# Decoder of two layers: memsets moved between engines and waits, semaphores cleared as a range, a different order in the ternary FFN and its neighbours, WKV decays in PSUM

## What was changed

It has six parts. (1) The semaphores of the first stage have consecutive numbers and are cleared by one instruction of SyncE on the range. (2) In the last group of Mamba, TensorE sums the last two quarters of states first and then multiplies the gated values by the output weight; the last transposes (`turn(3)`) come before four of the products. (3) Ten memsets ran on GpSimd behind retention's last norm: those of attention and BitNet now run there once `a_ready` is 2, at the start of retention; those of WKV go to VectorE, two behind the constants, one each ahead of the first two residual adds, and that of `a2` is dropped to one column. (4) In the ternary FFN the sum of squares of a tile is reduced beside the next tile's work, the residual comes one step later on VectorE, and for the last tile TensorE itself sums the squares against a column of ones ahead of the output product. (5) Of the BitNet comparisons, those of the second weight move from the FFN into attention, and the first comparison of the third weight moves one step earlier there. (6) In WKV `a2` and the result of the exponential of `ea` lie in PSUM, and GpSimd starts its subtractions when `a2` is done and not when the scan `o` is.

```diff
+    numbers = sorted(s.num for s in sems)
+    first, last = numbers[0], numbers[-1]
+    assert numbers == list(range(first, last + 1))
     with nc.Block() as block:
-        for i, engine in enumerate((block.sync, block.scalar, block.gpsimd, block.vector)):
-            @engine
-            def _(eng, mine=sems[i::4]):
-                for s in mine:
-                    eng.sem_clear(s)
+        @block.sync
+        def _(sp):
+            sp.sem_clear(range(first, last + 1))
...
                     pe.wait_ge(back_copied, k0 + 3)
-                    for q in (0, 1):
-                        for c in range(3):
-                            project(q, c)
                     sum_half(s0 + 2)
+                    sum_half(s0 + 3)
                     pe.wait_ge(scanned, SLOTS * NG)
-                    for q in (2, 3):
+                    for q in range(QT):
                         for c in range(2):
                             project(q, c)
-                    sum_half(s0 + 3)
-                    for q in (2, 3):
+                    turn(3, bank_p)
+                    for q in range(QT):
                         project(q, 2)
-                    turn(3, bank_p)
...
-    def pool(self, pool):
-
+    def pool(self, pool, clears):
+
+        pool.wait_ge(self.a_ready, 2)
+        for clear in clears:
+            clear(pool)
         pool.wait_ge(self.sh.const_ready, CONSTANTS)
-    def dve(self, dve):
+    def dve(self, dve, rwkv):
         nc, sc = self.nc, self.sc
...
         self.sh.constants(dve)
+        rwkv.clear_before()
         o_of = lambda q: self.sh.a[q // 2][:, q % 2 * DM:(q % 2 + 1) * DM]
...
                 q, par = add
+                rwkv.clear_beside(q)
...
-        def work(turn, hidden, output):
+        def work(turn, hidden, output, mean):
             if turn:
...
                         last.then_inc(self.h_ready, 1)
+            if mean and mean[0] < NT - 1:
+                q, par = mean
+
+                pe.wait_ge(self.sums_ready, q + 1)
+                if q:
+                    pe.wait_ge(self.ms_eps, q)
+                nc.tensor.matmul(b[0][:, q:q + 1], self.sums[:, par], self.sh.one[:], start=True, stop=True).then_inc(self.ms_ready, 1)
+                if q == 1:
+                    bit.quant_pe(pe, 1, a[0])
+            if output and output[0] == NT - 1:
+                q, par = output
+
+                pe.wait_ge(self.sq_ready, 2 * q + 2)
+                pe.wait_ge(self.xT_copied, NT)
+                for c in range(CH):
+                    last = nc.tensor.matmul(b[3][:, 0:1], self.sq[:, par, c * P:(c + 1) * P], self.sh.one[:], start=(c == 0), stop=(c == CH - 1))
+                last.then_inc(self.ms_ready, 1)
             if output:
...
                 last.then_inc(self.out_ready, 1)
-
-                pe.wait_ge(self.sums_ready, q + 1)
-                if q:
-                    pe.wait_ge(self.ms_eps, q)
-                last = nc.tensor.matmul(b[0][:, q:q + 1], self.sums[:, par], self.sh.one[:], start=True, stop=True)
-                last.then_inc(self.ms_ready, 1)
-                if q < 2:
-                    bit.quant_pe(pe, q, a[0])
-        skewed(pe, NT, 3, work)
+                if q == 0:
+                    bit.quant_pe(pe, 0, a[0])
+        skewed(pe, NT, 4, work)
...
                     nc.scalar.activation(self.sq[:, par, part], self.h2[:, par, part], ACT.Square).then_inc(self.sq_ready, 1)
-                if q < 2:
-                    bit.quant_act(act, q)
+                if q in (1, 2):
+                    bit.quant_act(act, q - 1)
         skewed(act, NT, 2, work)
...
-        def work(turn, square, output, norm):
+        def work(turn, square, sums, output, norm):
             if square:
...
                 q, par = output
+                column = b[0][:, q:q + 1] if q < NT - 1 else b[3][:, 0:1]
+
+                dve.wait_ge(self.ms_ready, q + 1)
+                nc.vector.tensor_scalar(self.ms[:, q:q + 1], column, 1.0 / HID, 2.0 ** -23, ALU.mult, ALU.add).then_inc(self.ms_eps, 1)
+            if sums and sums[0] < NT - 1:
+                q, par = sums
...
                 nc.vector.tensor_reduce(self.sums[:, par], self.sq[:, par].rearrange("p (c t) -> p t c", t=P), AX.X, ALU.add).then_inc(self.sums_ready, 1)
-            if output:
-                q, par = output
-                if q == 2:
-                    bit.quant_below(dve, 1)
-                if q == 3:
-                    bit.quant_above(dve, 1)
-
-                dve.wait_ge(self.ms_ready, q + 1)
-                nc.vector.tensor_scalar(self.ms[:, q:q + 1], b[0][:, q:q + 1], 1.0 / HID, 2.0 ** -23, ALU.mult, ALU.add).then_inc(self.ms_eps, 1)
             if norm:
...
             if output:
+                q, par = output
...
                 self.ln.stats(dve, q, self.ln.s[:, q, :], self.ln.summed, q + 1)
-                if q == 0:
-                    bit.quant_scale(dve, 0, a[0])
-                    bit.quant_below(dve, 0)
-                if q == 1:
-                    bit.quant_above(dve, 0)
-                    bit.quant_scale(dve, 1, a[0])
-        skewed(dve, NT, 4, work)
+            if sums and sums[0] == 0:
+                bit.quant_scale(dve, 0, a[0])
+                bit.quant_below(dve, 0)
+                bit.quant_above(dve, 0)
+            if output and output[0] == 2:
+                bit.quant_scale(dve, 1, a[0])
+        skewed(dve, NT, 5, work)
...
                 i, par = rot
+                if i == 2:
+                    bit.quant_below(dve, 1)
+                if i == 3:
+                    bit.quant_above(dve, 1)
...
                 i, par = sco
+                if i == NT - 1:
+                    bit.quant_below(dve, 2)
                 s3 = wide[par][:].rearrange("p (h s) -> p h s", s=SEQ)
...
                 if i == NT - 1:
-                    bit.quant_below(dve, 2)
                     bit.quant_above(dve, 2)
...
         self.kpad = sb("kpad", [P, HALVES, ROWS, PL])
-        self.a2, self.e2, self.ev2 = [sb(n, [P, HALVES, ROWS, PL]) for n in "a2 e2 ev2".split()]
+        self.a2 = [sh.pa[h][:, 0:ROWS * PL].rearrange("p (b t) -> p b t", t=PL) for h in range(HALVES)]
+        self.e2, self.ev2 = [sb(n, [P, HALVES, ROWS, PL]) for n in "e2 ev2".split()]
         self.o, self.pp, self.qq = [cut(HALVES, ROWS, PL) for _ in range(3)]
+        self.ex = [sh.b[h].rearrange("p (b t) -> p b t", t=SEQ) for h in range(HALVES)]
         self.uk, self.no, self.ea, self.eb, self.n1, self.n2, self.d1 = [cut(HALVES, ROWS, SEQ) for _ in range(7)]
...
...
-    def clear(self, pool):
-        nc = self.nc
-
-        for t, value in ((self.kpad, NEG), (self.a2, 0.0), (self.e2, 0.0), (self.ev2, 0.0), (self.wpad, 2 * NEG)):
-            nc.gpsimd.memset(t[:], value).then_inc(self.cleared, 1)
+    def clear(self, *pads):
+        for t, value in pads:
+            self.nc.vector.memset(t[:], value).then_inc(self.cleared, 1)
+
+    def clear_before(self):
+        self.clear((self.ev2, 0.0), (self.wpad, 2 * NEG))
+
+    def clear_beside(self, q):
+        if q == 0:
+            self.clear((self.kpad, NEG))
+        if q == 1:
+            self.clear((self.e2, 0.0))
...
         dve.wait_ge(self.loaded, 32)
-        dve.wait_ge(self.cleared, 5)
+        dve.wait_ge(self.cleared, 4)
         for k in range(KD):
             rows = slice(k * ROWS // KD, (k + 1) * ROWS // KD)
-            nc.vector.tensor_scalar(self.now(self.wpad[:])[:, rows], self.now(self.a2[:, 0])[:, rows], self.w[:, k:k + 1], None, ALU.add).then_inc(self.cleared, 1)
+            nc.vector.tensor_scalar(self.now(self.wpad[:])[:, rows], self.now(self.e2[:, 0])[:, rows], self.w[:, k:k + 1], None, ALU.add).then_inc(self.cleared, 1)
...
-        act.wait_ge(self.cleared, 7)
+        act.wait_ge(self.cleared, 6)
         act.wait_ge(self.loaded, 32)
...
-            for buf, ready, count in ((self.now(self.a2[:, h]), self.a2_sub, 2 * h + 2), (self.now(self.e2[:, h]), self.e2_sub, h + 1),
-                                      (self.ea[:, h], self.da_done, h + 1), (self.eb[:, h], self.db_done, h + 1)):
+            now_a, now_e = self.now(self.a2[h]), self.now(self.e2[:, h])
+            for dst, buf, ready, count in ((now_a, now_a, self.a2_sub, 2 * h + 2), (now_e, now_e, self.e2_sub, h + 1),
+                                           (self.ex[h], self.ea[:, h], self.da_done, h + 1), (self.eb[:, h], self.eb[:, h], self.db_done, h + 1)):
                 act.wait_ge(ready, count)
-                nc.scalar.activation(buf, buf, ACT.Exp).then_inc(self.exp_done, 1)
+                nc.scalar.activation(dst, buf, ACT.Exp).then_inc(self.exp_done, 1)
...
-                pool.wait_ge(self.o_done, h + 1)
+                pool.wait_ge(self.a2_sub, 2 * h + 2)
                 nc.gpsimd.tensor_tensor(now(self.e2[:, h]), now(self.kpad[:, h]), now(self.o[:, h]), ALU.subtract).then_inc(self.e2_sub, 1)
...
+                nc.vector.memset(self.a2[h][:, :, 0:1], 0.0).then_inc(self.pad_done, 1)
+
```

(27 more changed lines are left out.)

## What the kernel has to compute

```python
# x, ctx: [64, 64, 256] f32; every sub-layer is followed by x = layernorm(x + sublayer(x))
x = LN(x + mamba(x))                 # state-space scan, whole batch on every core
x = LN(x + retention(x, ctx, ctx))   # scores summed over the batch, 2 heads of 128
x = LN(x + ternary_ffn(x))
x = LN(x + attention(x))             # 16 query heads, 4 key/value heads, rope, causal
x = LN(x + wkv(w, u, k=x, v=ctx))
x = LN(x + bitnet_ffn(x))

def ternary_ffn(x):
    h = square(relu(x @ w1.T))                       # 256 -> 1024
    ms = mean(square(h), axis=-1, keepdims=True)
    return (h * rsqrt(ms + eps)) @ w2.T              # 1024 -> 256

def wkv_step(p, q, o, kt, vt):
    no = maximum(o, u + kt);  A = exp(o - no);       E = exp(u + kt - no)
    y = (A * p + E * vt) / (A * q + E)
    no2 = maximum(w + o, kt); A2 = exp(w + o - no2); E2 = exp(kt - no2)
    return A2 * p + E2 * vt, A2 * q + E2, no2

def quant_weight(w):                                 # bitnet_ffn, its three weights
    scale = mean(abs(w)) + 1e-5
    return clip(round(w / scale), -1, 1), scale
```

## Baseline

| | before |
|---|---|
| median of 3 runs | 1163.27 us (1156.9 to 1164.24) |
| profiled execution, its own time | 1156.43 us |
| span of its slowest core | 1154.6 us (cores 1147.3 to 1154.6) |
| busy TensorE / VectorE / ScalarE / GpSimd | 993.7 / 938.3 / 673.0 / 839.5 us |
| retention, 944.0 to 968.2 us | 24.2 us |
| ternary FFN, to the last tile's norm at 1011.4 us | 43.2 us |
| attention, to 1071.1 us | 59.7 us |
| WKV, to its last norm at 1109.1 us | 38.0 us |
| BitNet FFN, to the end | 45.5 us |

### One profiled run, no edit

The page is one execution under the profiler, slowest core; times in us unless marked ns, Lnnn a source line. Parts: engine busy times, 40 slices in busy tenths (PEclk is TensorE's granted clock), DMA queues, the critical chain, the costliest instruction groups (busy, mean ns, idle before and its releaser), DMA issues. The chain is left out here.

```text
span 1154.6 us, 17463 instructions; the slowest of 8 cores (1147.3 to 1154.6 us)
## 1 busy us (share of the span) xinstructions
PE 993.7 (86%) x6722; PEld 738.3 (64%) x6722; DVE 938.3 (81%) x982; ACT 673.0 (58%) x1110; POOL 839.5 (73%) x502
## 2 busy tenths in 40 slices
PE   4589989999998999899989999998998967867134
PEld 1256667767776877677777767776886845745012
DVE  3289889888989898999889989988988736747976
ACT  2675686578558855975687578558765313313223
POOL 0387799789978996999799879978998813221611
PEclk9789999999999999999999999999999978879556
DMA  5400150026001401230141015001600224100000
GB/s 136 147 1 1 29 183 1 1 72 186 1 17 59 147 1 38 92 92 1 38 120 64 1 39 182 2 19 38 196 12 1 66 81 135 37 1 1 0 1 18
DMA packets 39875, 65.12 MB, mean 56 GB/s; under 512 B 21616, under 2 KB 28528, under 8 KB 35056
## 3 DMA queue, kind: packets, MB, share of 16 engines
q1 hardware_dynamic: 39792, 64.01, 18.3%
HBM read 60.07 MB, written 3.93 MB: 55 GB/s over the span
## 5 line engine op out<-in xcount | busy, mean ns | idle before, releaser
L1032 POOL TENSOR_TENSOR m_h<-m_h,m_c_b 128x1024 f32<-128x1024 f32 x255 | 598.3, 2371 | 85.5 <-DVE m_h L1134 85.3
L1134 DVE TENSOR_TENSOR_SCAN m_h<-arena,m_bu 128x1024 f32<-128x1024 f32 x256 | 570.6, 2270 | 38.9 <-PE m_bu L497 37.7
L842 ACT ACTIVATE arena<-m_delta,m_a_neg 128x504 f32<-128x504 f32 x512 | 335.0, 710 | 50.0 <-DVE m_h L1134 50.0
L497 PE MATMUL m_bu<-arena,m_duT 64*128 64x256 f32 x2048 | 273.4, 401 | 33.2 <-DVE m_h L1134 32.9
L521 PEld LDWEIGHTS m_y<-m_ident,m_h 128*128 128x128 f32 x2048 | 232.8, 143 | 72.0 <-issue 61.8
L521 PE MATMUL m_y<-m_ident,m_h 128*128 128x128 f32 x2048 | 273.9, 277 | 0.0
L497 PEld LDWEIGHTS m_bu<-arena,m_duT 64*128 64x128 f32 x2048 | 186.9, 190 | 90.1 <-DVE m_h L1134 52.6
L1051 POOL TENSOR_TENSOR arena<-m_ident,m_bT 128x1024 f32<-128x1024 f32 x32 | 61.3, 1915 | 21.0 <-ACT m_bT L911 21.0
L575 PE MATMUL m_bank_q<-m_w_in,m_xg 128*128 128x128 f32 x512 | 63.2, 277 | 2.5 <-DVE m_sz L1183 2.5
L575 PEld LDWEIGHTS m_bank_q<-m_w_in,m_xg 128*128 128x128 f32 x512 | 60.1, 193 | 3.0 <-DVE m_sz L1183 2.7
L661 PE MATMUL m_bank_q<-m_w_out,m_sz 128*128 128x256 f32 x224 | 53.0, 379 | 0.0
(11 more groups left out here) (335 smaller groups left out, 1333.6 us busy)
## 6 DMA issues: line engine op xcount, KB each, us to landing
m_c_b<-c_scr SPq DMA_DIRECT2D x32, 1024.0 KB, 6.8
m_xg<-in_xT SPq DMA_DIRECT2D x32, 128.0 KB, 3.6
m_xtok<-in_x SPq DMA_DIRECT2D x8, 512.0 KB, 7.0
m_cg<-in_cT SPq DMA_DIRECT2D x8, 512.0 KB, 5.3
w_ternary<-m_tern_w SPq DMA_DIRECT2D x8, 256.0 KB, 3.5
t_w<-w_ternary SPq DMA_DIRECT2D x2, 1024.0 KB, 8.3
m_w_in<-in_w_in SPq DMA_DIRECT2D x2, 512.0 KB, 6.2
m_tern_w<-in_w_fc SPq DMA_DIRECT2D x4, 256.0 KB, 3.3
```

Source lines behind the costliest of these rows:

```text
L497: last = nc.tensor.matmul(out, duT[rows, k % 3, tau, :], diag[rows, (4 * j + nq) % DIAG_RING, tau], start=True, stop=True)
L842: nc.scalar.activation(dA[:, block_no % DA_RING, :, n, :, 1:], by_tile(delta[:, k % DELTA_RING, :])[:, :, :, 1:], ACT.Exp, scale=a_neg[:, ...
L1032: nc.gpsimd.tensor_tensor(h[:, s % H_RING], h[:, s % H_RING], c_b[:, nq].rearrange("p n (h b t) -> p h b n t", h=2, t=P)[:, half], ALU.mul ...
L1134: nc.vector.tensor_tensor_scan(h[:, s % H_RING].rearrange("p b n t -> p (b n t)"), dA[:, block_no % DA_RING, half * 2:half * 2 + 2].rearra ...
```

## Measured

The kernel now needs 1.2% less time.

| | before | after |
|---|---|---|
| median | 1160.09 us (4 runs, 1154.46 to 1164.24) | 1143.87 us (4 runs, 1143.27 to 1144.52) |
| ratio to before | | 0.9878, 95% interval 0.9854 to 0.9902 |
| profiled execution / span of its slowest core | 1156.43 / 1154.6 us | 1144.52 / 1142.7 us |

What follows compares the result with a forecast made beforehand. Mamba was taken to set the time up to 941 us, then a chain mostly through VectorE and TensorE. Terms 1 + 0.5 - 0.7 + 7 + 1.2 + 3.5 = 12.5 us, off 1163.27 and 2 us lower: 1149 us, range 1142 to 1156.

Steps and rivals of the forecast that it cites:

- Clearing: Gap of 2.64 us ahead of retention's first copy: clearing some hundred semaphores with one instruction should save about 1 us.
- The last group of Mamba: End of Mamba: reordered sums start the last gating earlier, but TensorE is busy there; a gain of 0.5 us.
- Collisions at the memsets' new places: Retention: GpSimd and VectorE may collide again for a moment at the memsets' new places; about 0.7 us lost.
- Memsets and FFN order, 7 us: Retention's end and FFN: ending the 5.92 us normalization and TensorE's waits gains 7 us, net of the direct sum.
- The direct sum of the last squares: FFN's last tile: summing the squares directly costs TensorE some 3 us, allowed for in the 7 us.
- Attention, 1.2 us: Attention: moved comparisons fit VectorE's idle times and one of 1.28 us leaves the chain; a gain of 1.2 us.
- WKV, 3.5 us: WKV: PSUM operands free several VectorE operations slowed beside GpSimd, and GpSimd starts later; a gain of 3.5 us.
- The strongest way to the other side: Whole kernel: VectorE-GpSimd collisions, later residuals and slower PSUM operands cost all that is won and 2 us more, 1165 us.
- The starting time: Whole kernel before: time put 2 us lower, as the 1163.27 us median lay near its runs' upper end.

## Looking back

### Why the prediction came out right, and where its steps missed

The prediction was 1149 us, from a sum of 12.5 us, with a range of 1142 to 1156 us and 0.64 for faster by over 1%. The measured time was 1143.87 us, 16.2 us under the 1160.09 us of the kernel before, and the ratio 0.9878 [0.9854, 0.9902]. The direction, the range and the likeliest class came out. That the sum came so near is in part luck: the stretch from Mamba's last scan to the end fell by 10.3 us on the cores that had no stall before and by 16.1 us on the profiled one. The 12.5 us lie between the two, and the prediction did not tell them apart. Clearing was sized too low, a loss was put in that did not come, and attention's gain did not appear on the profiled core.

**The main cause.** The time went to three places. On the profiled core, the slowest in both kernels, the part behind Mamba's last scan fell by 16.1 us: 3.4 us ahead of retention's last statistics, 8.4 us from there to attention's last norm (103.9 to 95.5 us), and 4.3 us in WKV and BitNet (81.3 to 77.0 us). The 8.4 us come from the memsets' place and the FFN's order (with the second weight's comparisons, which left it) together. Before, on four of the eight cores, a normalization of VectorE was held for 5.9 us while GpSimd ran ten memsets, TensorE waited for the squares behind it, and its clock fell to half; these cores needed 103.9 us (one 100.9), the four others 99.4 us. With the memsets alone put back, one core had the same 5.92 us, but the changed kernel's FFN order kept TensorE at the full clock, and the stretch was 95.4 us, against 92.1 to 95.9 us on the others. With the FFN's order alone put back it was 95.0 us on most cores and 99.1 us on two. With both put back it was 102.0 to 102.2 us on four stalled cores and 103.7 us on two. So neither part shows the whole gain when it is undone alone: the time was 1145.25 us with the memsets put back, 1147.94 us with the FFN's order put back, and 1151.01 us (the middle one of three runs) with both. The ratio of the last to the kernel before was 0.9922 [0.9884, 0.9961], and its interval overlaps that of the changed kernel; the finding rests on the stretches of the cores.

**Clearing.** Predicted 1 us, measured 1.83 us (2.64 to 0.81 us ahead of retention's first copy, on every core). The place of the gain was right, the term was sized too low.

**The last group of Mamba.** Predicted 0.5 us since TensorE is the limit there; measured 0.5 us in the median core (24.30 to 23.79 us) and 1.1 us on the profiled one. Neither this part nor the clearing was undone by itself; both are read from the stretches before and after.

**Collisions at the memsets' new places.** A loss of 0.7 us was put in; there was none. A cast of VectorE beside them took 0.30 us instead of 0.23, the first statistics came as long after the first copy as with the memsets elsewhere (4.72 us), and on five cores retention became 0.5 us shorter, as its first two matmuls behind the shorter gap ran at the full clock (0.46 us instead of 0.77).

**Memsets and FFN order, 7 us.** The size was right as a mean: the stretch from retention's last statistics to the FFN's last norm fell by 6.6 us in the mean of the eight cores, by 3.3 us on the four without a stall before and by 10.8 us on the profiled one. What the step missed is that the 5.92 us was not what every core paid. On core 0 of the kernel before, the same normalization came 0.09 us after the start of the first memset, just as on the profiled core. VectorE and then GpSimd on core 0, and last GpSimd on the profiled core:

```profile
...
967.82 0.47 DVE L1306 TENSOR_SCALAR r_xnorm<-k_resid,r_meanvar,r_rstd 128x256 f32<-128x256 f32 x1 [0.93 <-POOL r_rstd L1301]
968.21 0.67 DVE L1595 TENSOR_TENSOR arena<-arena 128x512 f32<-128x512 f32 x1
969.97 0.69 DVE L1595 TENSOR_TENSOR arena<-arena 128x512 f32<-128x512 f32 x1 [1.09 <-ACT arena L1565]
```

```profile
...
967.73 0.20 POOL L2117 MEMSET b_ones<- 128x128 f32 x1
967.87 0.62 POOL L1668 MEMSET a_v<- 128x204 f32 x2
...
```

```profile
...
968.12 0.21 POOL L2117 MEMSET b_ones<- 128x128 f32 x1
...
968.26 0.48 POOL L1668 MEMSET a_v<- 128x204 f32 x2
...
```

On core 0 the normalization took 0.47 us, and it was the memsets that waited (0.62 us for two, 0.48 on the profiled core); the squares beside them took their usual 0.67 and 0.69 us. So the stall is a race, and no run shows what decides it. The Trainium skill says in "SBUF — State Buffer", section "Who interferes with whom", that VectorE in a two-port mode and GpSimd exclude each other, and that an operation of VectorE with two SBUF inputs contends only with a GpSimd instruction that reads SBUF. The same section of the Trainium skill names tensor_scalar, which the normalization is, among the operations that can enter such a mode. The traces agree in that the normalization was blocked for up to 5.92 us and the squares (a product of two inputs) beside memsets, which read nothing, were not; no run shows in which mode the normalization ran. By the Trainium skill, in that section too, the side that issues first holds the ports for its whole instruction. Here the measurement goes further: the normalization, issued 0.09 us after the start of a memset of 0.21 us, waited for that one and the nine behind it. With the memsets put back into the changed kernel, stalls of 1.57 and 2.73 us ended between two memsets, the second of which took 0.14 to 0.15 us longer.

The direct sum of the last squares, put at some 3 us without a row behind it, took 1.93 us:

```profile
...
993.29 1.93 PE L1542 MATMUL k_pb<-k_one,arena 128*128 128x1 f32 x16
...
```

**Attention, 1.2 us: missed.** The step said that a comparison of 1.28 us leaves the chain and the others fit idle times. They did fit, and the one did leave. But attention went from 62.7 to 62.2 us on the four cores that had no stall before, and from 59.8 to 62.2 us on the profiled one. TensorE at that place on the profiled core before, on core 0 before, and on the profiled core after:

```profile
...
1061.12 1.84 PE L1762 MATMUL k_pb<-a_v,a_pT 64*64 64x17 f32 x64 [0.90 <-ACT a_pT L1788]
...
```

```profile
...
1056.10 2.92 PE L1762 MATMUL k_pb<-a_v,a_pT 64*64 64x17 f32 x64 [0.89 <-ACT a_pT L1788]
...
```

```profile
...
1053.37 2.93 PE L1774 MATMUL k_pb<-a_v,a_pT 64*64 64x17 f32 x64 [0.90 <-ACT a_pT L1800]
...
```

The 64 products took 1.84 us on the profiled core before and 2.92 us, at the half clock, on a core without a stall; both were hidden behind the two comparisons. After the change they take 2.93 us, and now VectorE's reciprocal waits for them for 0.90 us. With the FFN's order alone put back, the only comparison moved in attention is this one: attention took 62.7 us there on two cores with the clock low, as on the unstalled cores before, so the move gave nothing, and 58.6 us on six cores where the clock stayed up, against 59.8 us on the stalled cores before, so there it gave all of the 1.2 us. The error was to treat TensorE's durations in the rows as fixed.

The rest is a second fall of the clock, midway in attention. Before, it came on the cores without a stall and not on the profiled one. Core 0 and then core 1 before, 31 us into attention, stretch, length, busy us of PE, PEld, DVE, ACT and POOL, granted clock, DMA:

```profile
...
1034.88:1035.88 1.00, 1.00 (x7) 1.00 (x6) 0.00 (x0) 0.28 (x1) 0.00 (x0) 0.50 0.00 0
...
```

```profile
...
1042.28:1043.28 1.00, 1.00 (x6) 0.66 (x5) 0.00 (x0) 0.93 (x2) 0.00 (x0) 1.00 0.00 0
...
```

After the change it comes on all eight cores, for some 7 us, and attention takes 62.1 to 62.2 us. With the FFN's order put back it came on two cores of eight, at 62.7 us, and six took 58.6 us, so the fall costs 4 us. On those six the 3.0 us that the new FFN order wins in its own stage are more than offset (95.0 us for both stages, 95.5 us in the changed kernel); the new order pays on the two others (99.1 us), one of which was the slowest. Why the fall comes on some cores and in some orders and not in others was not settled by a run.

**WKV, 3.5 us.** Measured 3.8 us in the stage. With the operands alone back in SBUF it took 36.77 us, with all of it back 37.96 us, against 34.14 us: undone in that order, 2.6 us are PSUM's and 1.2 us GpSimd's later start. What PSUM wins shows in operations that read one operand from there: the product took 1.51 us with all of WKV back, 0.92 us with GpSimd's later start and the operands in SBUF, 0.69 us with one in PSUM, and a scan 1.72 and 1.23 us in the last two. The operation that only writes `a2` to PSUM and reads both inputs from SBUF still took 2.81 us for two beside GpSimd. To the end, PSUM's 2.6 us shrank to 0.5 us, since BitNet ran 2.2 us longer: its clock rose later. GpSimd's start was worth 3.1 us to the end, as BitNet took 40.7 us with it and 42.7 us without it. These 2 us of BitNet's clock fall to one part or the other by the order of undoing; firm is the sum of both, 3.6 us.

**The time.** The strongest way to the other side, that collisions, a later residual and PSUM eat the gain, did not occur in any of its three parts: the cast's 0.07 us was all that the memsets' new places cost, the FFN's stretch with the later residual is 3.0 us shorter than with the old order, and operands in PSUM were faster. The starting time was put 2 us under the median of three runs, 1163.27 us; a fourth run brought that median down by 3.2 us, so this guess was good. That 14 us (by the ratio) to 16 us (by the medians) came out rather than 12.5 us fits the stalled cores: the time is that of the slowest core, and before, a stalled one was 5.2 us behind an unstalled one (235.3 and 230.1 us from the last scan to the end, on three of the four).

### What to carry to other kernels

Read a stall on all cores before putting a price on it: an operation that takes fourteen times its usual time on one core may take its usual time on the next, and the slowest core pays the worst case. Where TensorE mostly waits, a microsecond taken from VectorE's chain can come back as matmuls at half clock, so look at the granted clock behind the place of the gain, and judge by the stretch to the end and not by the stage. Undo parts together as well as alone: here the part from the last scan to the end took 219.8 us; on a stalled core 220.0 us with the memsets alone put back, 219.4 us on six cores and 223.5 us on two with the FFN's order alone put back, and 226.3 to 226.9 us on four stalled cores with both.

### What the runs showed that was not expected

- A row of GpSimd memsets can hold one VectorE operation through many of them: 5.92 us across ten memsets of 0.2 to 0.97 us in one case, 1.57 us on three cores and 2.73 us on one in others, by the same program. The shorter ones ended between two memsets.
- A stall of 5.9 us in one stage can make the next stage faster: with it, attention took 58.5 us and without it 62.5 us in the same program, as TensorE's clock did not fall midway.
- One instruction that clears about a hundred semaphores as a range left 0.81 us between the stages instead of 2.64 us.
